# Epsilon and shift of two layer norms moved from VectorE to GpSimd, with new orders in the two stretches

### What does this kernel compute?

```python
def _layernorm(x, axis=-1, eps=1e-05):
    m = jnp.mean(x, axis=axis, keepdims=True)
    v = jnp.var(x, axis=axis, keepdims=True)
    return (x - m) / jnp.sqrt(v + eps)

x = L0_attn_x
x = x + _layernorm(_L0_attn_ref(_layernorm(x, axis=-1), ...), axis=-1)   # recurrence over time
x = x + _layernorm(_L0_ffn_ref(_layernorm(x, axis=-1), ...), axis=-1)    # SwiGLU, ternary weights
x = x + _layernorm(_L1_attn_ref(_layernorm(x, axis=-1), ...), axis=-1)   # 16 heads, 8 KV heads, window 256
x = x + _layernorm(_L1_ffn_ref(_layernorm(x, axis=-1), ...), axis=-1)    # 8 routed experts, one shared
return x
```

### Which lines change?

In the norms of the two stretches DVE keeps only the statistics. POOL, which made the power -0.5 alone, now makes three instructions per tile and norm: variance plus epsilon, the power, and the shift (minus mean times the power), each waiting for the one before by a semaphore. The two norm objects are marked `small=True`; a tile then counts two steps of DVE's statistics, not three. The calls for the shift disappear from DVE's lists. The lists of all five engines (SP, POOL, DVE, ACT, PE) in the two stretches are put in new orders, with the same calls otherwise.

```diff
     def _stats(self, dve, b, src, st, mv, ve, tag, ready, tiles):
-        sem, k, base = self.sem(tag + "_stat"), len(tiles), 3 * (TPB * b + tiles[0])
+        steps = 2 if self.small else 3
+        sem, k, base = self.sem(tag + "_stat"), len(tiles), steps * (TPB * b + tiles[0])
         for t in tiles:
             ready(TPB * b + t)
             dve.bn_stats(st[:, t, :], src(t)).then_inc(sem, 1)
         dve.wait_ge(sem, base + k)
         for t in tiles:
             dve.bn_aggr(mv[:, t, :], st[:, t, :]).then_inc(sem, 1)
+        if self.small:
+            return
         dve.wait_ge(sem, base + 2 * k)
         ts = slice(tiles[0], tiles[-1] + 1)
         dve.tensor_scalar(ve[:, ts, :], mv[:, ts, 1:2], LN_EPS, None, ALU.add).then_inc(sem, k)
+
+    def _rstd_shift(self, pool, b, mv, ve, r, sh, tag, tiles):
+        done = self.sem(tag + "_rstd")
+        for t in tiles:
+            n = TPB * b + t
+            if n == 0:
+                pool.wait_ge(self.nhalf_sem, 1)
+            pool.wait_ge(self.sem(tag + "_stat"), 2 * n + 2)
+            pool.tensor_scalar(ve[:, t, :], mv[:, t, 1:2], 1.0, LN_EPS, ALU.mult, ALU.add).then_inc(done, 1)
+            pool.wait_ge(done, 2 * n + 1)
+            pool.tensor_tensor(r[:, t, :], ve[:, t, :], self.nhalf[:, t, :], ALU.pow).then_inc(done, 1)
+            pool.wait_ge(done, 2 * n + 2)
+            pool.tensor_scalar(sh[:, t, :], mv[:, t, 0:1], r[:, t, :], -1.0, ALU.mult, ALU.mult) \
+                .then_inc(self.sem(tag + "_shift"), 1)
+
+    def y_rstd_shift(self, pool, b, tiles=range(TPB)):
+        self._rstd_shift(pool, b, self.mv, self.ve, self.r, self.sh, "y", tiles)
+
+    def x_rstd_shift(self, pool, b, tiles=range(TPB)):
+        self._rstd_shift(pool, b, self.mv2, self.ve2, self.r2, self.sh2, "x", tiles)
...
 # POOL, last head, the first lines of the stretch
             rms(5, 117)
             split_v(5, 117)
-            norm.y_rstd(pool, 0, (0,))
             rope_add(5, 117)
+            norm.y_rstd_shift(pool, 0, (0,))
+            weigh(3, 115)
             norm.x_add(pool, 0, (0,), True)
-            norm.x_rstd(pool, 0, (0,))
-            weigh(4, 116)
-            norm.y_rstd(pool, 0, (1,))
             rms(6, 118)
             split_v(6, 118)
+            norm.y_rstd_shift(pool, 0, (1,))
+            rope_add(6, 118)
+            weigh(4, 116)
             norm.x_add(pool, 0, (1,), True)
...
 # DVE, the end of the last head
             norm.lo(dve, 1, (2,))
-            sum_out(15, 127, False)
+            norm.y_stats(dve, 3, (3,))
             norm.lo(dve, 1, (3,))
-            norm.x_shift(dve, 3, (0,))
-            norm.y_stats(dve, 3, (3,))
+            norm.x_stats(dve, 3, (1,))
             norm.lo(dve, 2, (0,))
-            norm.x_stats(dve, 3, (1,))
-            norm.y_shift(dve, 3, (3,))
+            norm.x_stats(dve, 3, (2,))
             norm.lo(dve, 2, (1,))
-            norm.x_shift(dve, 3, (1,))
             norm.lo(dve, 2, (2,))
-            norm.x_stats(dve, 3, (2,))
+            norm.x_stats(dve, 3, (3,))
             norm.lo(dve, 2, (3,))
```

More of the change, by code:

```diff
@@ L738, in _ @@
             f.norm.tile_store(sp, 1)
+            f.norm.tile_load(sp, 5)
             f.norm.tile_store(sp, 2)
             f.norm.tile_store(sp, 3)
-            f.norm.tile_load(sp, 5)
             f.norm.tile_load(sp, 6)
@@ L974, in _ @@
+            f.norm.y_rstd_shift(pool, 2, (3,))
+            f.norm.x_add(pool, 2, (2,), True)
+            f.norm.x_rstd_shift(pool, 2, (0,))
             rms(0, 0)
             first_v_lo()
-            f.norm.y_rstd(pool, 2, (3,))
-            f.norm.x_add(pool, 2, (2,), True)
-            rope_add(0, 0)
+            f.norm.x_add(pool, 2, (3,), True)
+            f.norm.x_rstd_shift(pool, 2, (1,))
             rms(1, 1)
             split_v(1, 1)
-            f.norm.x_rstd(pool, 2, (0,))
+            rope_add(0, 0)
@@ L982, in _ @@
+            f.norm.y_rstd_shift(pool, 3, (0,))
+            f.norm.x_rstd_shift(pool, 2, (2,))
+            rms(2, 2)
             split_v(2, 2)
-            f.norm.x_rstd(pool, 2, (1,))
-            f.norm.x_add(pool, 2, (3,), True)
-            rms(2, 2)
             rope_add(1, 1)
-            f.norm.y_rstd(pool, 3, (0,))
+            f.norm.y_rstd_shift(pool, 3, (1,))
+            f.norm.x_add(pool, 3, (0,), True)
             rms(3, 3)
+            split_v(3, 3)
             rope_add(2, 2)
-            f.norm.x_add(pool, 3, (0,), True)
+            f.norm.y_rstd_shift(pool, 3, (2,))
@@ L1013, in _ @@
+            f.norm.x_rstd_shift(pool, 3, (1,))
             rope_add(6, 6)
             split_v(6, 6)
+            f.norm.x_add(pool, 3, (3,), True)
+            f.norm.x_rstd_shift(pool, 3, (2,))
+            rms(7, 7)
             split_v(7, 7)
-            f.norm.x_rstd(pool, 3, (1,))
-            rms(7, 7)
-            f.norm.x_rstd(pool, 3, (2,))
             weigh(3, 3)
-            f.norm.x_rstd(pool, 3, (3,))
+            f.norm.x_rstd_shift(pool, 3, (3,))
             rope_add(7, 7)
             rms(8, 8)
+            split_v(8, 8)
@@ L1172, in _ @@
+            norm.x_rstd_shift(pool, 0, (0,))
+            rope_add(7, 119)
+            weigh(5, 117)
+            norm.x_rstd_shift(pool, 0, (1,))
+            rms(8, 120)
+            split_v(8, 120)
+            norm.x_add(pool, 0, (2,), True)
+            norm.y_rstd_shift(pool, 0, (3,))
+            weigh(6, 118)
+            rope_add(8, 120)
             norm.x_add(pool, 0, (3,), True)
-            norm.x_rstd(pool, 0, (2,))
-            rope_add(8, 120)
-            weigh(6, 118)
+            rms(9, 121)
@@ L1176, in _ @@
             split_v(9, 121)
-            rms(9, 121)
-            norm.x_rstd(pool, 0, (3,))
+            norm.x_rstd_shift(pool, 0, (2,))
+            norm.y_rstd_shift(pool, 1, (0,))
+            weigh(7, 119)
+            rope_add(9, 121)
+            norm.x_add(pool, 1, (0,), True)
+            rms(10, 122)
             split_v(10, 122)
[L1180 to L1183, removed]
+            norm.x_rstd_shift(pool, 0, (3,))
@@ L1184, in _ @@
+            weigh(8, 120)
             rope_add(10, 122)
-            weigh(7, 119)
+            norm.y_rstd_shift(pool, 1, (1,))
+            rms(11, 123)
             split_v(11, 123)
-            rms(11, 123)
-            weigh(8, 120)
-            norm.y_rstd(pool, 1, (1,))
+            norm.x_add(pool, 1, (1,), True)
+            norm.y_rstd_shift(pool, 1, (2,))
+            weigh(9, 121)
             rope_add(11, 123)
             rms(12, 124)
-            norm.x_add(pool, 1, (1,), True)
@@ L1193, in _ @@
-            norm.x_rstd(pool, 1, (0,))
             split_v(12, 124)
+            norm.x_add(pool, 1, (2,), True)
+            norm.y_rstd_shift(pool, 1, (3,))
+            weigh(10, 122)
             rope_add(12, 124)
+            norm.x_add(pool, 1, (3,), True)
             rms(13, 125)
-            weigh(9, 121)
-            norm.x_rstd(pool, 1, (1,))
+            split_v(13, 125)
+            norm.x_rstd_shift(pool, 1, (0,))
+            norm.y_rstd_shift(pool, 2, (0,))
+            weigh(11, 123)
@@ L1209, in _ @@
-            norm.y_rstd(pool, 1, (3,))
             split_v(15, 127)
+            norm.x_rstd_shift(pool, 1, (3,))
+            norm.y_rstd_shift(pool, 2, (1,))
+            weigh(13, 125)
             rope_add(15, 127)
[L1212 to L1219, removed]
+            norm.x_add(pool, 2, (1,), True)
@@ L1744, in _ @@
-            f.norm.y_stats(dve, 3, (3,))
-            f.norm.lo(dve, 2, (2,))
-            split_qk(3, 3)
-            f.norm.y_shift(dve, 3, (3,))
-            inverse(2, 2)
-            f.norm.x_stats(dve, 3, (0,))
-            f.norm.lo(dve, 2, (3,))
-            rope(6, 6)
-            f.norm.x_shift(dve, 3, (0,))
-            split_p(0, 0)
+            f.add_up(dve, FL, 3, False, (3,))
+            split_qk(2, 2)
+            f.norm.y_stats(dve, 3, (3,))
+            rope(4, 4)
+            row_max(2, 2)
@@ L1754, in _ @@
+            split_qk(3, 3)
+            f.norm.lo(dve, 2, (1,))
+            inverse(1, 1)
+            f.norm.lo(dve, 2, (2,))
+            split_p(0, 0)
+            f.norm.x_stats(dve, 3, (0,))
+            rope(5, 5)
+            inverse(2, 2)
             f.norm.x_stats(dve, 3, (1,))
             row_max(3, 3)
-            f.norm.x_shift(dve, 3, (1,))
             split_e(0, 0)
+            split_p(1, 1)
+            split_qk(4, 4)
+            rope(6, 6)
+            split_e(1, 1)
+            f.norm.lo(dve, 2, (3,))
@@ L1981, in _ @@
             inverse(1, 113)
-            sum_out(13, 109, False)
+            sum_out(14, 110, False)
             split_qk(2, 114)
+            rope(3, 115)
             split_e(15, 111)
             split_p(0, 112)
-            rope(3, 115)
+            sum_out(15, 111, False)
             row_max(2, 114)
-            sum_out(14, 110, False)
+            rope(4, 116)
+            split_qk(3, 115)
+            inverse(2, 114)
             split_e(0, 112)
             split_p(1, 113)
```

(317 more changed lines are left out.)

688 lines of the change are left out of this document (271 added, 417 removed).

### What did one profiled run look like?

One profiled execution on the slowest core, in us unless ns is written; L12 is line 12 of the kernel. 1 busy time (PEld: TensorE's weight loads), 2 busy tenths in 40 slices (PEclk: granted clock), 3 DMA queues, 4 the chain that ended last, 5 costly groups with the idle time before them and its releaser, 6 DMA issues. The chain is left out here.

```text
span 2089.9 us, 33169 instructions
## 1 busy us (share of the span) xinstructions
PE 1974.8 (94%) x10142; PEld 1672.2 (80%) x10142; DVE 1504.8 (72%) x3538; ACT 1200.7 (57%) x2978; POOL 766.3 (37%) x1072
## 2 busy tenths in 40 slices
PE   7999999989999999999999989969989999999996
PEld 6677777768888888888888878757878898888875
DVE  7788555897776777677777768985467877775665
ACT  6752222576666666666666656764366776674342
POOL 3441000575555555555555546840600000000552
PEclk9999999999999999999999989989999999999998
DMA  7343010235000000000000000122789999984563
GB/s 259 126 139 128 26 36 21 91 126 162 21 12 21 10 21 10 21 11 1 21 10 21 30 1 16 52 76 96 250 313 326 314 316 311 314 313 144 200 206 117
DMA packets 82657, 245.03 MB, mean 117 GB/s; under 512 B 10800, under 2 KB 11440, under 8 KB 80592
## 3 DMA queue, kind: packets, MB, share of 16 engines
q1 hardware_dynamic: 77376, 226.46, 31.7%
q0 software_dynamic: 5120, 16.78, 2.2%
HBM read 207.81 MB, written 45.61 MB: 121 GB/s over the span
## 5 line engine op out<-in xcount | busy, mean ns | idle before, releaser
L282 PE MATMUL l_xp<-att_w_hi,xT_hi 128*128 128x512 f32 x512 | 210.2, 410 | 5.0 <-ACT att_qkv L2453 5.0
L282 PE MATMUL l_xp<-att_w_lo,xT_hi 128*128 128x512 f32 x512 | 203.5, 397 | 0.0
L282 PE MATMUL l_xp<-att_w_hi,xT_lo 128*128 128x512 f32 x512 | 203.4, 397 | 0.0
L921 POOL TENSOR_SCALAR att_pr<-att_pr,rec_ri 128x384 f32<-128x384 f32 (+2 forms) x256 | 141.3, 564 | 140.3 <-DVE rec_ri L1589 140.2
L2482 ACT ACTIVATE att_pr<-att_pr,rec_nb,rec_r 128x384 f32<-128x384 f32 (+2 forms) x256 | 168.5, 662 | 40.3 <-DVE rec_nb L1560 40.0
L1556 DVE CUSTOM_DVE_ANT_0 att_pr<-l_dd,att_mask 128x384 f32<-128x384 f32 (+2 forms) x256 | 119.5, 502 | 79.6 <-PE l_dd L282 62.7
L925 POOL TENSOR_TENSOR att_rot<-att_rot,att_rot 128x384 f32<-128x384 f32 x128 | 129.8, 1014 | 117.4 <-DVE att_rot L1583 117.4
L3913 POOL DMA_INDIRECT y<-moe_rows,moe_slotA x16 | 16.3, 1018 | 416.0 <-DMA moe_rows<-moe_lo_f 412.9
L2453 ACT ACTIVATE att_qkv<-l_xp 128x512 f32<-128x512 f32 x128 | 76.5, 598 | 145.6 <-PE l_xp L282 114.6
L1594 DVE TENSOR_TENSOR att_pT_lo<-l_out,att_pT_hi 128x768 fp32r<-128x768 f32 (+2 forms) x128 | 108.8, 850 | 24.8 <-ACT att_pT_hi L2475 24.5
L2475 ACT ACTIVATE att_pT_hi<-l_out 128x768 fp32r<-128x768 f32 (+2 forms) x128 | 92.5, 723 | 46.1 <-PE l_t L282 24.3
(11 more groups left out here) (327 smaller groups left out, 6563.5 us busy)
## 6 DMA issues: line engine op xcount, KB each, us to landing
y<-in_moe_rt SPq DMA_DIRECT2D x59, 704.0 KB, 6.1
y<-in_moe_rt SPq DMA_DIRECT2D x39, 768.0 KB, 6.5
moe_sraw_gu<-in_moe_sgu SPq DMA_DIRECT2D x44, 512.0 KB
moe_sraw_d<-in_moe_sd SPq DMA_DIRECT2D x44, 256.0 KB
moe_xs<-in_zeros SPq DMA_DIRECT2D x39, 256.0 KB, 7.1
moe_lo_f<-moe_xs SPq DMA_DIRECT2D x39, 256.0 KB, 6.8
moe_rows<-moe_lo_f SPq DMA_DIRECT2D x39, 256.0 KB, 6.4
att_raw_w<-in_qkv_w SPq DMA_DIRECT2D x8, 1024.0 KB, 4.8
```

The lines of the kernel that those rows point to most:

```text
L282: mm = pe.matmul(out, lhsT, rhs, start=(i == 0), stop=(i == len(terms) - 1))
L921: pool.tensor_scalar(p, p, ri[:, j % 2, g:g + 1], 1.0, ALU.mult, ALU.mult).then_inc(sa("p"), 1)
```

### How long did it take before?

| what | value |
| --- | --- |
| median of 3 runs | 2092.71 us (2083.91 to 2093.48) |
| profiled execution's own time | 2091.68 us |
| its span | 2089.9 us |
| PE busy | 1974.8 us (94%) |
| DVE busy | 1504.8 us (72%) |
| ACT busy | 1200.7 us (57%) |
| POOL busy | 766.3 us (37%) |

### What happened to the run time?

Faster: a run takes 1.1% less time than it did.

| kernel | median | runs | range |
| --- | --- | --- | --- |
| before | 2091.59 us | 4 | 2083.91 to 2093.48 |
| changed | 2067.55 us | 4 | 2065.59 to 2067.93 |

The ratio is 0.989 with a 95% interval of 0.9864 to 0.9916.

A forecast was written before the change was run, and what follows sets the result against it. The prediction took VectorE, not the matmuls, to bound the two changed stretches, with PE leading elsewhere. 9 us from the last head and 3 from the weight group, together 12 off 2092.7, gave 2080.5 us, range 2068 to 2094.

The forecast's parts named there:

- 9 us from the last head: Last head: 9.8 to 13.8 us come off VectorE, which sets the pace; 9 us of them expected to reach the end.
- 3 us from the weight group: Last weight group: VectorE less full and PE less idle (4.84 us in its first 50), so 3 us counted.
- time outside the two stretches was put at nothing: Outside the last head and last weight group: PE leads and nothing is changed, so no gain was counted.
- the new orders count as nothing: Both stretches: the new orders by themselves were counted as nothing.
- The price on POOL: Both stretches: POOL gains 64 small instructions in each, at 196 ns, 12.5 us a stretch, and has room for them.
- the feared way to 2105 us: Both stretches: in-order POOL's 25 us extra delays rope additions and softmax weights; half on path gives 2105 us; slower by over 0.5%: 0.09.

### Why was the prediction wrong?

The kernel fell from 2091.59 to 2067.55 us; 2080.5 with a range of 2068 to 2094 had been forecast. The direction was right; the sum behind the size was not. It had two terms, 9 us from the last head and 3 us from the weight group, and nothing from the rest (2092.7 less 12 is 2080.7; 2080.5 was written). Cut at events that both traces have, the last head gained 11.3 us, the weight group 3.9 us, and attention's heads 1 to 6, which lie between the two, 12.2 us; the rest lost 1.3 us. That is 26.1 us between the two traces, and 24 between the medians.

**The step that failed, and the main cause: time outside the two stretches was put at nothing, but DVE's loop over heads 1 to 6 stands at another place in its program, which gave 12.2 us, about half of the gain.** The prediction said that PE leads outside the two stretches and that nothing is changed there. The calls in the loop are indeed the same, but the change takes 64 instructions out of DVE's program ahead of it (an epsilon and a shift for each of 32 norms in the weight group). The loop went from 678.1 to 665.9 us. With 64 idle instructions put back ahead of it the changed kernel's loop took 678.4 us; the same 64 idle instructions in the kernel before, with nothing else changed, brought it to 666.0. Over seven kernels the loop took 677.1 to 678.4 us in the three that have it at the old place and 665.8 to 666.0 in the four that have it elsewhere (64 instructions earlier in two, 32 earlier in one, 64 later in one), whatever the orders and the owner of epsilon and shift.

How it comes about, by the traces: at each of the five jumps back DVE stands still for 2.5 to 2.8 us, in all seven kernels. At the old place it stands still a second time, 1.5 to 1.8 us, at every jump, between the first row maximum of the loop and its readout; at the other places never. PE's gap at the jump is then 2.9 to 3.2 us, and not 1.5 to 1.8 with 0.6 a little later. In the kernel before, the granted clock over the 5 us behind the first of these gaps is 0.66, so that part of the time PE runs at 1.2 GHz; in the changed kernel it is 1.00. Over the loop that is 8.0 us of longer matmuls and 4.2 us of idle time.

That the second standstill is a wait for the next block of DVE's instructions, because the loop begins shortly before the end of a block, is inferred and not shown. For it speaks that no wait on another engine explains the standstills, and that in all 15 second standstills of the three kernels the readout starts 1.7 to 1.9 us after the start of a fetch of instructions; in three of them this fetch began some 0.3 us later, and these three are the longest (1.75 to 1.77 us; the others 1.50 to 1.64). Where the loop stands elsewhere, a fetch begins at the same moment and nothing waits for it. But the trace does not say which engine a fetch serves. That places repeat every 128 instructions, as was assumed, was not tested either: in all three slow kernels the loop has the same number of DVE's instructions ahead of it (1301 in the trace up to the first jump). The Trainium skill, "Runtime: NRT & Kernel Launch", section "Instruction fetch mechanics", says that each engine fetches its instructions ahead in sequence and that a taken branch to a target outside its window has to fetch a block first. If the loop's start lies outside that window, the rule puts a standstill at every jump, and the trace agrees with 2.5 to 2.8 us. That page's blocks are 16 KiB; in the loop the trace has 56 fetches of 8.2 KB each, beside five of 16 KB on another queue. If such a fetch is a block, the measurement decides for the smaller size, and by an estimate with the page's 512 instructions in 32 KiB it holds about 128. The page says nothing of a second standstill.

**That the move by itself brings 9 us in the last head, because DVE is full: wrong.** The step was: DVE is busy 48.92 and 47.54 of 50 us in the last head, 9.8 to 13.8 us come off it, so about 9 us reach the end. In the changed kernel DVE's work in it fell by 12.5 us (171.72 to 159.19), so the relief itself was sized rightly. The last head did gain 11.3 us (207.5 to 196.2), so the number came out nearly right, but by luck. With epsilon and shift moved to POOL and all five engines' lists left in their old orders, DVE had 7.6 us less to do in this stretch, and the stretch took 207.6 us. A busy share of 95 to 98% showed that DVE had work all the time, not that the end waits for each of its instructions: with fixed lists for five engines the freed time became new waits, part of them for POOL (DVE's wait for the RMS norm's factor rose from 6.1 to 10.5 us). What a lighter DVE would give without the load on POOL was not run and stays open.

**That the new orders count as nothing: wrong.** The move paid only together with them. With the orders of the change and epsilon alone given back to DVE, the last head took 199.1 us, 8.4 of the 11.3 us. With epsilon and the shift both given back, it took 237.7 us, with DVE standing still 30.4 us for POOL's power. So with the shift on DVE at those places these orders lose. Whether other orders, planned for epsilon and shift on DVE, could gain as much stays open; it was not tried.

**The price on POOL.** It was put at 196 ns for each of 64 instructions, 12.5 us in the last head; the epsilon took 205 ns and the shift 301, 16.2 us in all. In the new orders POOL had the room, and the feared way to 2105 us did not come; in the old orders POOL's load shows in the waits above, and the last head stayed as long as before.

**The weight group.** 3 us were forecast and the two traces differ by 3.9 (140.5 and 136.6). With epsilon and shift on POOL in the old orders it took 141.2 us, so here too the orders seem to count. But two traces with the same code in this stretch differ by 1.5 us (140.5, and 139.0 with 64 idle instructions ahead), and with epsilon given back to DVE in the new orders it took 132.1 us, which none of these steps explains. Nothing finer can be said of it.

### What carries over to other kernels?

A change ahead of a rolled loop moves the loop in its engine's program, and in this kernel that alone was worth half a per cent; before a gain is put down to the work that was removed, cut both traces at common events and look whether unchanged stretches moved too, then put the same number of idle instructions back. A full engine is not yet the limit when every engine follows a fixed order: take the work off with the old orders first, and see whether anything is gained. A short instruction that waits for another engine costs an in-order engine its wait, not only its duration (here 30.4 us of waiting for 7.2 us of shifts).

### What was not expected of the hardware?

- Where DVE's loop begins in its program decided a standstill of 1.5 to 1.8 us at each of five jumps, and with PE's clock behind it 12 us over the whole loop.
- A gap of 3.1 us on PE was followed by 5 us at a mean granted clock of 0.66; behind a gap of 1.6 us it stayed at 1.00.
- 64 instructions that only add to a semaphore, at the start of DVE's program, were not hidden by its wait for the first data: they moved DVE's first addition in the first SwiGLU from 216.4 to 220.9 us in the changed kernel and from 215.8 to 220.8 us in the kernel before. The trace has most of them 93 ns apart.
- POOL's shift (mean times the power of another tile times minus one) took 301 ns for 128x1, its epsilon (variance times one plus a constant) 205 ns.
